# Attention weights of a four-lane decoder kernel: scores formed a second time with the keys on partitions

**Trace summary.** How to read it: one execution, slowest core, us unless ns; L and a number is a source line. 1 busy time by engine, 2 the same in 40 slices (tenths; PEclk the granted TensorE clock), 3 DMA queues, 4 the chain that set the end, 5 groups by cost and what they waited for, 6 DMA issues and landing times.

```text
span 1668.0 us, 32434 instructions
## 1 busy us (share of the span) xinstructions
PE 1237.4 (74%) x12902; PEld 882.6 (53%) x12902; DVE 1085.6 (65%) x2066; ACT 700.0 (42%) x1604; POOL 446.6 (27%) x511
## 2 busy tenths in 40 slices
PE   3877979257877789778887877867775266479996
PEld 1333333146765577657676656656554245346664
DVE  4777687437477876878777787677664288623332
ACT  3232332113445555565464664555443143124432
POOL 2465666412210122111211111111100015523332
PEclk9988989657966688786898879778855598779998
DMA  7053523699700122111221110100000464223332
GB/s 245 26 190 110 182 101 114 229 305 333 229 26 14 37 78 79 35 45 30 69 74 49 51 30 24 37 23 15 14 7 7 131 241 146 80 53 61 60 60 36
DMA packets 125268, 153.32 MB, mean 92 GB/s; under 512 B 24960, under 2 KB 110016, under 8 KB 121600
## 3 DMA queue, kind: packets, MB, share of 16 engines
q1 hardware_dynamic: 117968, 141.87, 27.0%
q0 software_dynamic: 7152, 9.38, 3.5%
HBM read 78.63 MB, written 72.59 MB: 91 GB/s over the span
## 4 chain that ended last, share of the span: by engine, by line
PE 44%; DVE 30%; issue 6%; ACT 6%; DMA 5%; POOL 5%; SPq 2%; POOLq 0%; DVEq 0%
PE ps L1062 31%; PE ps L1236 6%; DVE ptf L1887 5%; PE ps L1065 4%; DVE st L1925 4%; DMA out<-ptf 3%; ACT big L1534 3%; SPq L930 2%; POOL ptf L1633 1%; POOL ptf L1634 1%; DVE st L1870 1%; ACT ptf L1540 1%; DVE big L1873 1%; DVE vhl L1900 1%; POOL qst L1639 1%
## 5 line engine op out<-in xcount | busy, mean ns | idle before, releaser
L1534 ACT ACTIVATE big<-ps,st 128x128 f32<-128x128 f32 x768 | 208.5, 400 | 98.6 <-DVE st L1927 98.6
L1236 PE MATMUL ps<-ident,big 128*128 128x128 f32 x1024 | 185.2, 343 | 45.7 <-DVE ptf L1887 31.7
L1540 ACT ACTIVATE ptf<-ps 128x1024 f16<-128x1024 f32 x128 | 131.0, 1032 | 168.1 <-PE ps L1236 167.8
L1236 PEld LDWEIGHTS ps<-ident,big 128*128 128x128 f32 x1024 | 154.5, 179 | 65.8 <-DVE ptf L1887 31.0
L1887 DVE TENSOR_TENSOR ptf<-ps,ptf 128x1024 f16<-128x1024 f32 x128 | 154.2, 1214 | 49.7 <-ACT ptf L1540 49.6
L1668 POOL TENSOR_TENSOR rstd<-mv,eps 128x1 f32<-128x1 f32 x64 | 12.5, 195 | 544.3 <-DVE mv L1858 544.3
L1925 DVE TENSOR_REDUCE st<-ps 128x8 f32<-128x1024 f32 x96 | 116.4, 1212 | 29.2 <-PE ps L1062 28.6
L1062 PE MATMUL ps<-experts,ptf 128*128 x312 | 100.6, 384 | 0.0
L1633 POOL TENSOR_TENSOR ptf<-big 128x512 f32<-128x512 f32 x40 | 63.2, 1581 | 127.5 <-DVE big L1734 127.5
L869 POOL DMA_INDIRECT out<-ptf x39 | 60.7, 1557 | 136.1 <-DMA out<-ptf 69.8
L1443 ACT ACTIVATE qst<-ptf 128x1024 f16<-128x1024 f32 x32 | 33.8, 1057 | 136.5 <-POOL ptf L1634 136.5
(11 more groups left out here) (341 smaller groups left out, 2969.5 us busy)
## 6 DMA issues: line engine op xcount, KB each, us to landing
scratch<-blank SPq DMA_DIRECT2D x10, 1950.0 KB, 18.7
q_kept<-qst SPq DMA_DIRECT2D x32, 512.0 KB, 4.8
xall<-q_kept SPq DMA_DIRECT2D x8, 1024.0 KB, 5.1
vhl<-v_kept SPq DMA_DIRECT2D x64, 128.0 KB, 2.9
vall<-q_kept SPq DMA_DIRECT2D x8, 1024.0 KB, 5.0
big<-in_gu SPq DMA_DIRECT2D x8, 1024.0 KB, 5.5
ptf<-scratch SPq DMA_DIRECT2D x39, 130.0 KB, 2.1
k_kept<-kst SPq DMA_DIRECT2D x8, 512.0 KB, 4.2
```

The source lines that it names most:

```text
L1236: m = pe.transpose(ps_f(u, j // 4, P, (j % 4) * P), big[u][:, c], ident[:])
L1534: m = f(big[u][:, i * P:(i + 1) * P], ps_all[u][:, j * P:(j + 1) * P], ACT.Exp, scale=scale, bias=st32[u][:, 3, i:i + 1])
L1540: S(u, f(pt_h[u][:, 1024 * h:1024 * h + 1024], ps_all[u], ACT.Copy), f"pt{n}h{h}")
```

**Timings so far.**

| | before |
|---|---|
| median of 3 runs (lowest, highest) | 1668.99 us (1663.14, 1670.45) |
| the profiled execution, its span | 1669.84 us, 1668.0 us |
| TensorE matmul busy over the span | 1237.4 us (74%) |
| VectorE, ScalarE, GpSimd busy over the span | 1085.6, 700.0, 446.6 us |
| 360 to 1300 us: TensorE, weight loads, VectorE, ScalarE, GpSimd busy | 735.37, 597.22, 674.49, 482.75, 141.43 us |
| granted TensorE clock, 360 to 1300 us, as a share of full speed | 0.77 |
| chain that ended last: TensorE, VectorE, ScalarE | 44%, 30%, 6% of the span |

**Computes.**

```python
# local attention
scores = jnp.where(mask, -jnp.inf, einsum('bhqd,bhkd->bhqk', q, k) * scale)
probs = softmax(concatenate([scores, sink_col], -1), -1)[..., :-1]
out = einsum('bhqk,bhkd->bhqd', probs, v)
...
# cross attention, 16 heads of 16, no mask
scores = einsum('bqhd,bkhd->bhqk', q, k_img) * scale
img_x = einsum('bhqk,bkhd->bqhd', softmax(scores, -1), v_img)
...
# 4 x 8 query heads of 8, no mask
scores = einsum('bsqhd,bthd->bqhst', qh, kh) * scale
a_dot = einsum('bqhst,bthd->bsqhd', softmax(scores, -1), vh)
```

**Change tried.** Scores of the two unmasked attentions are formed as before, but only for their maxima. The maxima, divided by -16, are written into free columns of the packed queries, where the packed keys hold 16; the queries are transposed a second time, and a second product with keys on partitions gives scores less their maxima, already turned. One exponential goes over eight heads and leaves f32 weights, which are multiplied with f32 values in one product. The f32 transposes, the f16 copies and the low parts remain for the local attention alone. There the four f16 parts of queries and keys are stacked on 128 rows, so that two products stand where six stood, and are loaded in ten transfers where there were three. The local weights are divided on VectorE. The lists of the four engines are written anew in an order that fits the new stages; GpSimd clears the free columns.

```diff
...
-        k_kept = kept("k_kept", (NSEQ, P, 2, 4, T), H16)
+        k_kept = kept("k_kept", (NSEQ, P, 2, 4, WIN + T), H16)
...
-            khl = [b[:].rearrange("p a n -> p (a n)")[:, 0:640].bitcast(H16).rearrange("p (l a t) -> p l a t", l=2, a=4)
...
+            lane["af"] = lane["af"] + [b[:, 1024:1280] for b in lane["ptf"][2:]]
+            lane["aT"] = lane["aT"] + [b[:, 1280:1536].rearrange("p (k t) -> p k t", k=KT_) for b in lane["ptf"][2:]]
+            k_twice = [b[:].rearrange("p a n -> p (a n)")[:, 0:640].bitcast(H16).rearrange("p (k t) -> p k t", k=NKV)
+                       for b in kf] + [sb_m(f"k_twice{u}", [P, NKV, WIN + T], H16)[:] for u in (2, 3)]
+            k_low = [sb_m(f"k_low{u}", [P, NKV, WIN + T], H16)[:] for u in range(2)]
...
+        q_again = [b[:, 1024:2048] for b in pt_h]
+        lg = [b[:, 1536:1664].rearrange("p (n e) -> p n e", n=2) for b in big]
+        wt = [b[:, 1664:1792] for b in big]
...
+        def fourth(packed, nh, dh):
+            return packed.rearrange("p (h b d) -> p h b d", h=nh, b=4)[:, :, 3, :]
...
             def load_q(u):
                 before(u, "wo0")
-                move(qhl[u].bitcast(H16), q_kept[seq(u)].rearrange("p l a h n -> p (l a h n)"), f"q_in{u}")
-                for lo in range(2):
-                    move(khl[u][:, lo, :, 32:160], k_kept[seq(u), :, lo], f"q_in{u}")
+                q, k = q_kept[seq(u)], k_kept[seq(u)]
+                for lo, a in ((0, 0), (0, 1), (1, 0), (1, 1)):
+                    r = slice(32 * (2 * (lo ^ (u % 2)) + a), 32 * (2 * (lo ^ (u % 2)) + a) + 32)
+                    move(q_rows[u][r].rearrange("d v h i m -> d v (h i m)"),
+                         q[:, lo, a].rearrange("(v d) h n -> d v (h n)", v=4), f"q_in{u}")
+                for n in range(4):
+                    a = n % 2
+                    move(k_twice[u][32 * n:32 * n + 32].rearrange("d (v h) t -> d v (h t)", h=2),
+                         k[:, 0, 2 * a:2 * a + 2].rearrange("(v d) h t -> d v (h t)", v=4), f"q_in{u}")
+                for a in range(2):
+                    r = slice(64 * (u % 2) + 32 * a, 64 * (u % 2) + 32 * a + 32)
+                    move(k_low[u // 2][r].rearrange("d (v h) t -> d v (h t)", h=2),
+                         k[:, 1, 2 * a:2 * a + 2].rearrange("(v d) h t -> d v (h t)", v=4), f"q_in{u}")
...
                 for b in range(2):
                     for hf in range(2):
                         add(ps_f(u, b, 256, hf * 256), identm[:], mask[:], hf == 0)
-                qv = [b[u].rearrange("p (a h i m) -> p a h i m", a=2, h=2, i=NBLK) for b in (q_h, q_l)]
+                high = slice(64 * (u % 2), 64 * (u % 2) + 64)
                 for hf in range(2):
                     for i in range(NBLK):
                         for b in range(2):
                             kvl = 2 * pair + b
-                            r = slice(32 * kvl, 32 * kvl + 32)
                             o = ps_f(u, b, 64, hf * 256 + i * 64)
-                            for ab in range(2):
-                                q1, q2 = [v[r, ab, hf, i, :] for v in qv]
-                                k1, k2 = [khl[u][r, lo, ab * 2 + hf, 32 * i:32 * i + 64] for lo in range(2)]
-                                m = add3(o, q1, q2, k1, k2)
+                            q, keys = q_rows[u][:, kvl, hf, i, :], slice(32 * i, 32 * i + 64)
+                            add(o, q, k_twice[u][:, 2 * kvl + hf, keys])
+                            m = add(o, q[high], k_low[u // 2][high, 2 * kvl + hf, keys])
                 S(u, m, f"s0p{pair}")
...
-            def p_transposes(u, n, h):
-
-                if n == "0":
-                    W(f"n0{h}", u)
-                if h == 0:
-                    W("s0m1" if n == "0" else f"e{n}1", u)
-                else:
-                    W(f"pt{n}l0", u)
+            def p_transposes(u, h):
+
+                W(f"n0{h}", u)
+                W("pt0l0" if h else "s0m1", u)
                 for j in range(8):
                     c = slice((8 * h + j) * P, (8 * h + j + 1) * P)
                     m = pe.transpose(ps_f(u, j // 4, P, (j % 4) * P), big[u][:, c], ident[:])
-                S(u, m, f"pT{n}{h}")
+                S(u, m, f"pT0{h}")
...
+            def queries_again(u, n):
+                W(f"s{n}m1", u)
+                S(u, pack_transposes(u, 0, qp, 8), f"q{n[0]}rp")
+
+            def shifted1(u, half):
+                W("x10" if half else "qR1", u)
+                for j in range(8):
+                    h = head_at(8 * half + j, 2)
+                    r = slice(64 * (h % 2), 64 * (h % 2) + 64)
+                    c = slice((h // 2) * P, (h // 2 + 1) * P)
+                    m = mm(ps_f(u, j // 4, P, (j % 4) * P), kp[u][r, c], q_again[u][r, c], True, True)
+                S(u, m, f"u1p{half}")
+
             def pv(u, n, tiles, vp):
 
-                nkh, dv = vp[u].shape[2:4]
-                W(f"pt{n}l1", u)
+                nkh, dv = vp[u].shape[1:3]
+                W(f"x{n}1", u)
                 for j in range(16):
-                    c = slice(j * P, (j + 1) * P)
                     h = head_at(j, tiles)
-                    m = mm3(ps_f(u, 0, dv, h * 32), pt_h[u][:, c], pt_l[u][:, c],
-                            vp[u][:, 0, h % nkh, :], vp[u][:, 1, h % nkh, :])
+                    m = mm(ps_f(u, 0, dv, h * 32), big[u][:, j * P:(j + 1) * P], vp[u][:, h % nkh, :], True, True)
                 S(u, m, f"pv{n}")
...
+            def of_head3(hh):
+                r, h = slice(32 * (hh % 4), 32 * (hh % 4) + 32), hh % NHM
+                return r, slice((hh // 4) * P, (hh // 4 + 1) * P), slice((h // 4) * P, (h // 4 + 1) * P)
+
             def scores3(u, sixteen, half):
 
                 n = "3" + "ab"[sixteen]
-                if half == 0:
-                    W("pv3a_out" if sixteen else "mem_out", u)
-                else:
-                    W(f"e{n}0", u)
+                W(f"s{n}m0" if half else "s3am1" if sixteen else "mem_out", u)
                 for j in range(8):
-                    hh = 16 * sixteen + head_at(8 * half + j, 4)
-                    h = hh % NHM
-                    r = slice(32 * (hh % 4), 32 * (hh % 4) + 32)
-                    m = mm(ps_f(u, j // 4, P, (j % 4) * P), qp[u][r, (hh // 4) * P:(hh // 4 + 1) * P],
-                           kp[u][r, (h // 4) * P:(h // 4 + 1) * P], True, True)
+                    r, q, k = of_head3(16 * sixteen + head_at(8 * half + j, 4))
+                    m = mm(ps_f(u, j // 4, P, (j % 4) * P), pt_h[u][r, q], kp[u][r, k], True, True)
                 S(u, m, f"s{n}p{half}")
+
+            def shifted3(u, sixteen, half):
+                n = "3" + "ab"[sixteen]
+                W(f"x{n}0" if half else "pv3a_out" if sixteen else "qR3", u)
+                for j in range(8):
+                    r, q, k = of_head3(16 * sixteen + head_at(8 * half + j, 4))
+                    m = mm(ps_f(u, j // 4, P, (j % 4) * P), kp[u][r, k], q_again[u][r, q], True, True)
+                S(u, m, f"u{n}p{half}")
...
-            def exps(u, n, h, scale):
-                W(f"s{n}m{h}", u)
-                if n == "0":
-                    k = slice(16 * h, 16 * h + 16)
-                    f(st32[u][:, 1, k], st32[u][:, 1, k], ACT.Exp, scale=scale)
-                    c = slice(1024 * h, 1024 * h + 1024)
-                    m = f(big[u][:, c], big[u][:, c], ACT.Exp, scale=scale)
-                else:
-                    for j in range(8):
-                        i = 8 * h + j
-                        m = f(big[u][:, i * P:(i + 1) * P], ps_all[u][:, j * P:(j + 1) * P], ACT.Exp, scale=scale,
-                              bias=st32[u][:, 3, i:i + 1])
-                S(u, m, f"e{n}{h}")
-
-            def turned_high(u, n, h):
-                W(f"pT{n}{h}", u)
-                S(u, f(pt_h[u][:, 1024 * h:1024 * h + 1024], ps_all[u], ACT.Copy), f"pt{n}h{h}")
+            def exps0(u, h):
+                W(f"s0m{h}", u)
+                k, c = slice(16 * h, 16 * h + 16), slice(1024 * h, 1024 * h + 1024)
+                f(st32[u][:, 1, k], st32[u][:, 1, k], ACT.Exp, scale=SCALE0)
+                S(u, f(big[u][:, c], big[u][:, c], ACT.Exp, scale=SCALE0), f"e0{h}")
+
+            def exps(u, n, h):
+                W(f"u{n}p{h}", u)
+                scale = float(DHX if n == "1" else DHM) ** -0.5
+                S(u, f(big[u][:, 1024 * h:1024 * h + 1024], ps_all[u], ACT.Exp, scale=scale), f"x{n}{h}")
+
+            def turned_high(u, h):
+                W(f"pT0{h}", u)
+                S(u, f(pt_h[u][:, 1024 * h:1024 * h + 1024], ps_all[u], ACT.Copy), f"pt0h{h}")
...
             def rs(u, n):
                 W(f"var{n}", u)
                 inverse_root(u, f"rstd{n}", rstd[u][:, 0:1], mv[u][:, 1:2], 0)
+                if n == 1:
+                    own.mark(pool.memset(fourth(qp[u], NHX, DHX), 0.0))
+                if n == 2:
+                    own.mark(pool.memset(fourth(qp[u], 32, DHM), 0.0))
```

(169 more changed lines are left out.)

204 lines of the change are left out of this document (63 added, 141 removed), and 19 rows, old and new, of the table DONE.

**After the run.** The kernel now needs 11.2% more time.

The changed kernel takes 1856.26 us (median of 4 runs, 1847.49 to 1857.92), the one before 1668.68 us: a ratio of 1.112, 95% interval 1.1075 to 1.1164. It is slower by 188 us.

The account below looks back on a forecast made before the run. The prediction took TensorE's work plus hand-overs around the exponentials to bound the middle stage; 50 us less work and 45 us less waiting made about 845 us for 940, giving 1575 us for the kernel, range 1520 to 1625.

Parts of the forecast that it names:

- The f32 product of weights and values would cost what an f32 transpose does: Middle stage, TensorE: one f32 product replaces three f16 ones; if as dear as an f32 transpose, 135 us for 67.
- The stacked local scores would save 20 to 25 us: Middle stage, TensorE: a third as many local score products, using more rows each, take 20 to 25 us off.
- TensorE would net 25 to 60 us less and set the floor: Middle stage: after work removed and added, TensorE has 25 to 60 us less, and this saving sets the floor.
- second scores: Middle stage, TensorE: 768 added second score products at about 62 ns each, 48 us more.
- queries' transposes: Middle stage, TensorE: 256 added transposes of the queries, some 20 us more.
- the shorter hand-overs: Middle stage, around the exponentials: shorter waits between engines give back part of TensorE's idle 17%, 45 us of waiting.
- the other side: Middle stage: few-column f32 products far dearer than a transpose, or clock at 0.75; about 1,690 us, chance 0.06 slower.
- VectorE about 95 us less: Middle stage, VectorE: low parts and some packing go, 32 divisions of about 1.2 us come; about 95 us less.
- ScalarE about 170 us less: Middle stage, ScalarE: fewer f16 copies and joined exponentials, with new copies of the queries; about 170 us less.
- the f32 transposes 135 us less: Middle stage, TensorE: three in four f32 transposes of the weights go, 768 at 176 ns, 135 us.

**Why the prediction was wrong.**

The prediction was a gain of about 94 us, to 1575 us; the kernel lost 188 us. **The main cause is the f32 product of weights and values.** Replacing it by three f16 products per head, with all else of the change in place, took the kernel from 1856 to 1641 us, under the 1670 us of the kernel before. The second cause is the order of the stacked local scores, worth 140 us alone; with both put right the kernel took 1514.5 us.

1. *The f32 product of weights and values would cost what an f32 transpose does, 176 ns a head, 135 us in all for the 67 us of the f16 products.* This step failed. It took a transpose, which is one record of a weight load and a matmul, for a product, which is two: 768 products are 1,536 passes with a weight load each, and they held TensorE for 296 us, 161 us more than the sum had. The price of one pass was nearly right, 193 ns beside 183 ns for a transpose in the same kernel: the second pass is 135 us of the error, and the 17 ns more a pass, at a granted clock of 0.65, are the other 26 us. A pass does not go by its columns here: with up to 32 of them instead of 9 or 17, the same 32 passes took the same 7.00 us at a clock of 0.50. An f16 product took 30 ns, though it too loads 128x128 weights; that the load is the cost is the likely reading and not shown apart from other fixed costs. The page "TensorE: Matmul & The Clock Gate" of the Trainium skill says, under "Weight-path perf modes", that the fast load of 128 weights is not given to f32; the trace agrees in the direction, 193 ns a pass in f32 against 30 ns in f16.

2. *The stacked local scores would save 20 to 25 us.* This step failed too, by about 115 us: their line went from 87.67 to 181.76 us. The count of products fell to a third as told, but the new ones alternate between 128 and 64 rows, and TensorE starts one only 133 ns (granted clock 1.00) or 167 ns (0.50) after the other. With all products on 128 rows first and those on 64 rows after, they start 35 and 62 ns apart and the line takes 70.13 us, a saving of 18 us over the kernel before, near the forecast. So the size was right for the products and the order was overlooked. The page "TensorEngine Tiling (Array Packing)" of the Trainium skill says, under "Key Properties", that changing the tiling mode drains the engine; the trace agrees as far as alternating costs some 100 ns a product more than grouping (133 for 35 ns, 167 for 62 ns).

3. *TensorE would net 25 to 60 us less and set the floor.* The terms as stated come to less than that: 135 us (transposes) and 20 to 25 us (local scores) off, 48 (second scores), 20 (queries' transposes) and 68 us (the f32 product over the f16 ones) on, which is 19 to 24 us less. The idea that TensorE's work holds the stage was right, and so the error came through in full. The stage's TensorE time rose by 319 us: 229 for the products of weights and values, 94 for the local scores, 59 for the second scores and 28 for the queries' transposes, less 138 for the f32 transposes, which is 272; the other 47 us are nearly all products that the change does not touch and that ran longer, at a lower granted clock, such as the output projection, 115.6 us before and 130.6 after. A lower share of idle time gave 129 us back, more than the 45 that were forecast, and not by the shorter hand-overs that were meant: the other engines now wait for TensorE. ScalarE waited 192 us for it ahead of the exponentials.

4. *The granted clock might fall, as the other side.* It did, from 0.77 to 0.65 over the stage, and the prediction named both halves of what happened, dear products with few columns and a lower clock. It gave that side a chance of 0.06 and 1,690 us, 166 us under what was measured. No run changed the clock alone, but the trace has both levels: 32 f32 passes took 7.00 us at 0.50 and 3.74 us at 1.00, so all 1,536 would take some 180 us at 1.00 throughout (an estimate, 48 times 3.74 us), still far over the 67 us of the f16 products before. The alternating local scores depend on it less, 167 and 133 ns apart. The drop followed the two dear groups: with the f32 products replaced alone the stage had 0.70, with the local scores grouped alone 0.71, with both 0.77 again.

5. *VectorE about 95 us less, ScalarE about 170 us less, the f32 transposes 135 us less.* Right: 104, 172 and 138 us. But only the transposes are TensorE's, and TensorE held the stage, and the kernel did not get shorter by the rest. With both causes removed it is 9.4% faster than the kernel before: the stage is 152 us shorter, with TensorE busy 82 us less. That kernel is not a like replacement, since it leaves out the low parts of the weights and values; what it would cost to form them was not measured.

That the new lists of the four engines starve each other is refuted as a cause of the loss: with the same lists, three f16 products for the f32 one and the local scores grouped, the stage took 808 us, for 960 us before the change.

**What to carry to other kernels.**

While few columns are streamed over 128x128 weights, cost a TensorE product by the passes it becomes, not by its columns: one f32 product can then be dearer than three f16 ones. (With many columns it is otherwise: the f32 products of 384 columns in the changed kernel took 42.0 us for 64 passes, 656 ns each.) A row of another operation, such as a transpose, can price a pass and still hide how many passes there are; look for a row of a true product of that type and count its records. When products of different row counts are to be mixed, put all of one count together before the next.
